# One decoder layer on one core: the same instructions, with the hand-written call order of all five engines changed

### Which function is being tuned?

```python
x = layernorm(x + mamba2(x))                 # 16 heads of 16 channels, state size 64
x = layernorm(x + cross_attention(x, ctx))   # 16 heads of 16, softmax over 77 masked rows
x = layernorm(x + relu(x @ W1 + b1) @ W2 + b2)   # 256 -> 1024 -> 256

# mamba2, per head: logA, X (16), B (64), C (64) = linear / silu(linear) of the head's 16 channels
cum  = cumsum(logA)
A_ss = where(i >= j, exp(cum[i] - cum[j]), 0)
Y    = (A_ss * (C @ B.T)) @ X
out  = (gate * Y) @ W_out.T + b_out
```

### Which lines change?

The five lists are written anew. Every call of the kernel before is there once, with the same instructions, buffers and waits; only positions differ. The written-out fill reaches to tile 11 where it reached to tile 6, TensorE's loop runs over s = 6 to 15 where it ran over 4 to 16, and its pass begins at another call. Calls with numbers outside the tiles (ln3_out(-5), ffn2(-4), tok(32)) do nothing. Since the banks are dealt in the order of TensorE's list, which call inherits whose bank changes too.

```diff
@@ -568,104 +552,187 @@
             tok(1)
             cum(0)
             bc(0, 0)
+            bc(0, 1)
             cum(1)
-            bc(0, 1)
             tok(2)
+            warm(1)
+            ecum(1)
             diff(0, 0)
-            ecum(1)
-            warm(1)
             diff(0, 1)
...
+            diff(5, 0)
+            score(2)
+            pv(0)
+            diff(5, 1)
+            state_in(4)
+            y(4)
+            gate(4)
...
-            for s in range(4, 17):
-                pv(2 * s - 8)
-                diff(2 * s - 3, 0)
-                score(2 * s - 6)
-                ffn1(s - 6, range(6, 8))
-                attn_proj(2 * s - 8)
-                diff(2 * s - 3, 1)
-                state_in(2 * s - 4)
-                y(2 * s - 4)
-                gate(2 * s - 4)
-                tok(2 * s - 1)
-                ffn2(2 * s - 12)
-                bc(s - 1, 1)
-                gmat(2 * s - 3, 0)
-                gmat(2 * s - 3, 1)
...
+            for s in range(6, 16):
+                ecum(2 * s - 3)
                 out_proj(2 * s - 4)
-                ecum(2 * s - 3)
                 ffn2(2 * s - 11)
-                pv(2 * s - 7)
-                state_in(2 * s - 3)
-                state_turn(2 * s - 4)
                 query(2 * s - 5)
                 attn_proj(2 * s - 7)
                 ecum(2 * s - 2)
@@ -673,22 +740,62 @@
                 diff(2 * s - 2, 1)
                 score(2 * s - 5)
                 ffn1(s - 5, range(0, 3))
-                state_turn(2 * s - 3)
-                cum(2 * s - 1)
                 gate(2 * s - 3)
                 inter(2 * s - 3)
                 y(2 * s - 3)
-                inter(2 * s - 2)
                 tok(2 * s)
                 ffn1(s - 5, range(3, 6))
+                state_turn(2 * s - 3)
                 gmat(2 * s - 2, 0)
+                gmat(2 * s - 2, 1)
                 bc(s, 0)
                 cum(2 * s)
                 out_proj(2 * s - 3)
                 query(2 * s - 4)
-                gmat(2 * s - 2, 1)
+                pv(2 * s - 6)
+                inter(2 * s - 2)
+                diff(2 * s - 1, 0)
+                score(2 * s - 4)
+                ffn1(s - 5, range(6, 8))
+                attn_proj(2 * s - 6)
+                diff(2 * s - 1, 1)
+                y(2 * s - 2)
+                state_in(2 * s - 2)
+                tok(2 * s + 1)
+                gate(2 * s - 2)
+                ffn2(2 * s - 10)
+                bc(s, 1)
+                gmat(2 * s - 1, 0)
+                gmat(2 * s - 1, 1)
+                pv(2 * s - 5)
+                state_in(2 * s - 1)
+                cum(2 * s + 1)
+                state_turn(2 * s - 2)
...
+            for s in range(6, 16):
+                cum_top(2 * s - 1)
+                u_top(2 * s - 9)
+                query(2 * s - 5)
+                ecum(2 * s - 2)
+                exp_diff(2 * s - 2, 0)
+                exp_diff(2 * s - 2, 1)
                 hidden(s - 5, range(0, 3))
                 p_soft(2 * s - 5)
                 tok(2 * s)
                 hidden(s - 5, range(3, 6))
+                state_turn(2 * s - 3)
+                bc(s, 0)
                 cum_top(2 * s)
-                bc(s, 0)
                 query(2 * s - 4)
                 o_turn(2 * s - 6)
                 exp_diff(2 * s - 1, 0)
                 hidden(s - 5, range(6, 8))
                 exp_diff(2 * s - 1, 1)
-                u_top(2 * s - 8)
                 p_soft(2 * s - 4)
                 tok(2 * s + 1)
+                u_top(2 * s - 8)
                 bc(s, 1)
-                u_top(2 * s - 7)
                 ecum(2 * s - 1)
+                state_turn(2 * s - 2)
                 o_turn(2 * s - 5)
-                query(2 * s - 3)
-                state_turn(2 * s - 2)
-                ecum(2 * s)
-                exp_diff(2 * s, 0)
-                exp_diff(2 * s, 1)
-                cum_top(2 * s + 1)
-            state_turn(29)
...
+            for s in range(6, 17):
+                ln3_out(2 * s - 12)
                 ln1_stats(2 * s - 4)
+                p_blocks(2 * s - 6, 1)
+                cum_rest(2 * s - 1)
+                state_add(2 * s - 3)
                 ln3_stats(2 * s - 11)
-                p_blocks(2 * s - 6, 1)
-                state_add(2 * s - 3)
-                ln3_out(2 * s - 12)
                 ln1_out(2 * s - 4)
                 ln2_stats(2 * s - 7)
                 x1_blocks(2 * s - 4)
                 soft_sub(2 * s - 5, range(0, 2))
                 soft_sub(2 * s - 5, range(2, 4))
                 ln2_out(2 * s - 7)
-                cum_rest(2 * s - 1)
                 y_decay(2 * s - 3)
                 x2_blocks(2 * s - 7)
                 y_out(2 * s - 3)
                 soft_sum(2 * s - 5)
+                log_a(2 * s)
+                ln3_out(2 * s - 11)
+                a_times_g(2 * s - 2, 0)
+                a_times_g(2 * s - 2, 1)
+                p_blocks(2 * s - 5, 0)
+                ln1_stats(2 * s - 3)
+                p_blocks(2 * s - 5, 1)
+                cum_rest(2 * s)
                 y_decay(2 * s - 2)
-                log_a(2 * s)
-                a_times_g(2 * s - 2, 0)
-                p_blocks(2 * s - 5, 0)
+                ln1_out(2 * s - 3)
+                soft_sub(2 * s - 4, range(0, 2))
+                soft_sub(2 * s - 4, range(2, 4))
+                ln2_stats(2 * s - 6)
+                state_add(2 * s - 2)
+                x1_blocks(2 * s - 3)
+                soft_sum(2 * s - 4)
+                y_out(2 * s - 2)
+                log_a(2 * s + 1)
+                ln2_out(2 * s - 6)
+                ln3_stats(2 * s - 10)
+                x2_blocks(2 * s - 6)
+                a_times_g(2 * s - 1, 0)
+                a_times_g(2 * s - 1, 1)
+                p_blocks(2 * s - 4, 0)
...
             soft_sub(30, range(0, 2))
-            ln3_out(23)
             soft_sub(30, range(2, 4))
-            ln1_stats(31)
             ln2_stats(28)
             ln3_stats(24)
-            ln3_stats(25)
+            y_decay(32)
             ln1_out(31)
             soft_sum(30)
+            n_last(30, range(0, 2))
             ln2_out(28)
             ln3_out(24)
-            n_last(30, range(0, 2))
+            ln3_stats(25)
             x2_blocks(28)
             n_last(30, range(2, 4))
...
 
             eng.memset(St[:, :, :, :, :], 0.0).then_inc(s_zero, 1)
             eng.memset(vb[:, :, :, :, :], 0.0).then_inc(v_zero, 1)
+            split_w(0)
+            x_resid(0)
             decay(0, 0)
             decay(0, 1)
-            x_resid(0)
             decay(1, 0)
+            decay(1, 1)
             ln1_rstd(0)
-            decay(1, 1)
...
+            for s in range(6, 16):
+                h_low(s - 5, 3)
+                decay(2 * s - 1, 1)
                 ln2_rstd(2 * s - 6)
-                decay(2 * s - 1, 0)
+                u_rest(2 * s - 8)
                 soft_norm(2 * s - 4, range(0, 2))
-                decay(2 * s - 1, 1)
+                ln3_rstd(2 * s - 10)
+                soft_norm(2 * s - 4, range(2, 4))
+                x_resid(2 * s - 2)
+                x2_bias(2 * s - 8)
                 x2_bias(2 * s - 7)
-                soft_norm(2 * s - 4, range(2, 4))
+                x1_bias(2 * s - 4)
+                ln1_rstd(2 * s - 2)
+                x_resid(2 * s - 1)
                 u_rest(2 * s - 7)
-                ln3_rstd(2 * s - 10)
-                ln1_rstd(2 * s - 2)
                 ln3_rstd(2 * s - 9)
-                x1_bias(2 * s - 3)
-                x_resid(2 * s - 1)
+                ln2_rstd(2 * s - 5)
                 decay(2 * s, 0)
-                ln2_rstd(2 * s - 5)
                 h_hi(s - 4, 0)
-                x2_bias(2 * s - 6)
                 h_low(s - 4, 0)
+                decay(2 * s, 1)
+                h_hi(s - 4, 1)
                 soft_norm(2 * s - 3, range(0, 2))
                 soft_norm(2 * s - 3, range(2, 4))
-                decay(2 * s, 1)
-                h_hi(s - 4, 1)
                 ln1_rstd(2 * s - 1)
+                h_low(s - 4, 1)
                 h_hi(s - 4, 2)
-                h_low(s - 4, 1)
                 h_low(s - 4, 2)
-                x_resid(2 * s)
+                x1_bias(2 * s - 3)
+                decay(2 * s + 1, 0)
                 h_hi(s - 4, 3)
-                u_rest(2 * s - 6)
-                h_low(s - 4, 3)
-                x1_bias(2 * s - 2)
+            h_low(11, 3)
+            decay(31, 1)
...
@@ -1798,78 +2135,116 @@
                 eng.dma_start(out[128 * n:128 * n + 128, :], res[:, n % 2, :]).then_inc(store[n % 2], DMA)
 
             start()
+            store_out(-4)
+            store_out(-3)
+            start_weights()
+            load_x(2)
+            store_out(-2)
+            load_resid(0)
+            load_resid(1)
+            load_w(0)
+            start_kv()
             rows(0)
-            start_kv()
             rows(1)
-            load_resid(0)
-            start_weights()
```

(154 more changed lines are left out.)

560 lines of the change are left out of this document (385 added, 175 removed).

### Where does the old version spend its time?

The page is one execution under the profiler, slowest core; times in us unless marked ns, Lnnn a source line. Parts: engine busy times, 40 slices in busy tenths (PEclk is TensorE's granted clock), DMA queues, the critical chain, the costliest instruction groups (busy, mean ns, idle before and its releaser), DMA issues.

```text
span 670.1 us, 22057 instructions
## 1 busy us (share of the span) xinstructions
PE 632.9 (94%) x8342; PEld 542.3 (81%) x8342; DVE 553.6 (83%) x1335; ACT 455.1 (68%) x1115; POOL 469.1 (70%) x756
## 2 busy tenths in 40 slices
PE   6989988889999999999999999999999999999897
PEld 4667766668888888888888888888888888899786
DVE  2367778888899898989899898889889898898764
ACT  3967657677778686868678686868678686433332
POOL 1342666667878687787868687787869687879563
PEclk7799998889999999999999999999999999999999
DMA  3422455444344444545345443445345453634201
GB/s 111 175 52 45 119 119 149 118 128 124 97 121 128 128 119 101 127 127 133 110 121 146 110 136 81 129 138 132 101 124 148 104 138 97 158 96 119 48 17 32
DMA packets 86950, 75.54 MB, mean 113 GB/s; under 512 B 44989, under 2 KB 81725, under 8 KB 86845
## 3 DMA queue, kind: packets, MB, share of 16 engines
q1 hardware_dynamic: 86429, 73.85, 41.2%
q10 hardware_dynamic: 416, 0.28, 0.1%
HBM read 41.53 MB, written 31.72 MB: 109 GB/s over the span
## 4 chain that ended last, share of the span: by engine, by line
PE 74%; DVE 12%; ACT 6%; issue 3%; DMA 2%; POOL 1%; SPq 1%; ACTq 0%; POOLq 0%; DVEq 0%
PE bank L520 12%; PE bank L532 11%; PE bank L365 9%; PE bank L309 5%; PE bank L426 4%; PE bank L499 4%; PE bank L468 4%; PE bank L379 3%; PE bank L509 2%; PE bank L486 2%; PE bank L293 2%; PE bank L352 2%; PE bank L321 2%; PE bank L540 2%; PE bank L393 2%
## 5 line engine op out<-in xcount | busy, mean ns | idle before, releaser
L1115 DVE TENSOR_TENSOR E<-bank,E 128x512 f32<-128x512 f32 x128 | 81.8, 680 | 21.2 <-PE bank L365 17.5
L1503 POOL TENSOR_TENSOR P<-P,rc 128x308 f32<-128x308 f32 x120 | 80.8, 700 | 21.0 <-DVE rc L1276 20.9
L1463 POOL TENSOR_SCALAR_AFFINE_SELECT E<-E 128x508 f32<-128x508 f32 x128 | 80.3, 651 | 0.0
L365 PE MATMUL bank<-Cc,Bc 64*128 64x128 f32 x1024 | 72.6, 287 | 3.7 <-DVE cmat L1098 2.7
L818 ACT ACTIVATE E<-bank 128x512 f32<-128x512 f32 x128 | 68.0, 599 | 10.9 <-PE bank L352 10.6
L365 PEld LDWEIGHTS bank<-Cc,Bc 64*128 64x128 f32 x1024 | 63.2, 192 | 14.4 <-issue 5.6
L532 PE MATMUL bank<-w2h,hh 128*128 128x256 f32 x256 | 74.5, 291 | 0.0
L1527 POOL TENSOR_TENSOR hl<-hr,hh 128x512 fp32r<-128x512 f32 x56 | 72.1, 1297 | 0.3
L532 PE MATMUL bank<-w2l,hh 128*128 128x256 f32 x256 | 71.7, 280 | 0.0
L532 PE MATMUL bank<-w2h,hl 128*128 128x256 f32 x256 | 71.7, 280 | 0.0
L897 ACT ACTIVATE hr<-bank,cst 128x256 f32<-128x256 f32 x128 | 54.7, 495 | 18.6 <-PE bank L520 16.7
(11 more groups left out here) (126 smaller groups left out, 1795.5 us busy)
## 6 DMA issues: line engine op xcount, KB each, us to landing
turn_p<-TP SPq DMA_DIRECT2D x120, 160.0 KB, 2.8
PT<-turn_p SPq DMA_DIRECT2D x30, 640.0 KB, 4.2
xr<-in_x SPq DMA_DIRECT2D x32, 128.0 KB, 2.5
out<-res SPq DMA_DIRECT2D x32, 128.0 KB, 2.8
xT<-in_xT SPq DMA_DIRECT2D x15, 256.0 KB, 3.1
turn_x<-xr SPq DMA_DIRECT2D x120, 32.0 KB, 1.8
tT<-turn_x SPq DMA_DIRECT2D x30, 128.0 KB, 2.7
turn_x<-x SPq DMA_DIRECT2D x120, 32.0 KB, 2.0
```

The costliest lines, as they stand in the source:

```text
L365: i = eng.matmul(b_g[n, u, r][:, 128 * q:128 * q + 128], Bc[k, g % 2, 2 * q + u, cols(n)], Cc[k, g % 2, 2 * q + u, cols(n)], start=True, s ...
L1115: eng.tensor_tensor(E[:, h % 4, r, :, :], b_g[n, u, r][:, :].rearrange("p (h t) -> p h t", h=4), E[:, h % 4, r, :, :], ALU.mult).then_inc( ...
L1463: eng.affine_select(out=E[:, h % 4, r, :, 0:127], in_=E[:, h % 4, r, :, 0:127], compare_op=ALU.is_ge, fill=0.0, base=0, pattern=[[0, 4], [ ...
L1503: eng.tensor_tensor(v, v, rc[:, n % 2, 4 * j:4 * j + 4].unsqueeze(2).to_broadcast([128, 4, S]), ALU.mult).then_inc(p_norm, 1)
```

### What were the times without the change?

| | |
|---|---|
| median of 3 runs | 672.87 us (669.32 to 675.18) |
| span of the profiled execution, first to last instruction | 670.1 us |
| busy: TensorE, VectorE, GpSimd, ScalarE | 94%, 83%, 70%, 68% |
| TensorE's granted clock, mean | 0.980 of full speed |

### Faster or slower?

Faster: a run takes 0.87% less time than it did.

The changed kernel takes 667.6 us (median of 12 runs, 663.45 to 669.82) where the kernel before, beside it, takes 673.47 (12 runs, 669.32 to 676.04): ratio 0.9913, 95% interval 0.9884 to 0.9942. That is 5.9 us faster, forecast were 10.4. The profiled execution fell from 670.1 us to 665.9, by 4.2 us.

A forecast was written before the change was run, and what follows sets the result against it. TensorE's work and order bound the steady part, hand-overs between engines the fill; the tail had named waits. Boundaries -6.4, score's wait -1.5, fill -0.7 and tail -1.8 sum to -10.4 us: 662.5 us from 672.87, range 651 to 676.

The forecast's parts named there:

- The boundary's price: TensorE's steady part: each tiling-mode boundary removed saves 0.2 us, 32 of them 6.4 us.
- Their work stays covered: Steady passes: VectorE's and ScalarE's work stays hidden while VectorE's 35 us lies under TensorE's new 37.0 us.
- the takes that it looked up: Steady pass: other bank takes checked eight places back, found ready by 0.4 to 2.5 us, bc(s, 0) by nothing.
- their work is the same: Steady pass: cum_rest, y_decay, ln1_stats and state_add on VectorE and ScalarE only change places, with unchanged work.
- my first rival: Steady passes: VectorE takes over, passes stay at 37.75 us, only fill and tail gain, 670.4 us; chance 0.12.
- Score's wait: Steady part: TensorE's wait at score for ScalarE's exp shrinks by 0.15 us a pass, 1.5 us in ten.
- The fill: Start of the kernel: +1.2 - 1.1 - 0.8 = -0.7 us, between bounds of +5 and -6.
- the rival on the loads: Fill: 3.2 MB of loads ahead of rows(0) delay tile 0, fill up to 5 us late, 668.2 us; chance 0.11.
- the +1.2 us for the warm burst: Fill: ecum(1) now follows TensorE's 3.4 us warm-up burst, making tile 0 1.2 us later.
- Half of the eight boundaries: Fill: eight fewer mode boundaries, worth 1.6 us if TensorE bounds and 0 if not; half, 0.8 us, counted.
- The tail: End of the kernel: both p_turn(30) waits, 0.79 and 1.02 us, go, -1.8 us; bounds 0 and -2.7.
- GpSimd: Steady pass: h_low(g, 3) ready 1.8 us ahead of ffn2, cost 0; rival that it holds ffn2, 684.5 us, chance 0.10.

The follow-up runs named there:

- e4: Changed kernel with SyncE's first part (early loads and row copies) back in the order of the kernel before: 671.63 us, ratio 0.9996.
- b1: Kernel before with only the start of SyncE's queue changed, all first loads ahead of rows(0) to rows(2): 675.07 us, ratio 1.0019.

### Why was the prediction half right?

*The boundary's price: right.* 0.47 and 0.64 us for gate, 1.99 for two gmat (343.88 to 345.87) for 1.98; the Trainium skill (TensorEngine Tiling (Array Packing), Key Properties) says that a change of tiling mode drains the engine, and the trace agrees: 0.17 us a boundary. Undoing one merger on the open side cost most of its price.

*"Their work stays covered": the step that failed.* I set VectorE's 35 us of work against TensorE's 37.0 a pass. That is right for the whole pass (taking 0.7 us of VectorE's work out gave nothing), and says nothing of a stretch. From score to ffn1's fifth product TensorE needs 6.87 us of its own after the change (334.88 to 341.51 + 0.24), and VectorE 7.08: four soft_sub, ln2_out, y_decay, x2_blocks, y_out, in that order. The prediction names the takes that it looked up, and ffn1's of gate's bank is not among them. It also says "their work is the same", and that did not hold in time: ln2_out took 0.76 us in this place for 0.41, with GpSimd's h_low, which the new list puts there, running beside it. With 0.41 y_out would end near 6.73 us behind the score's start, ahead of TensorE's 6.87 (an estimate from these rows; no run moved h_low, so it is not tested). Behind it log_a ends as late, fed by a second chain from the same score: soft_sub, ScalarE's exp (1.23 us), its table load (1.28), the silu of tok. So most of what was saved inside that stretch was given back, and my first rival came true for the first half of a pass, though not by its mechanism. Diff, with what score waits behind it, took another 0.27 us a pass, partly for cum_rest and ScalarE's ec; the rest of that stays open.

*Score's wait: wrong.* 0.15 us a pass was to go; L463 still stands 0.19 us for ec, 0.6 us in four passes where the kernel before had 0.8, and has a new stand of 0.3 us for cum_rest.

*The fill: small as forecast, but by luck.* The loads ran at 307 GB/s, not at 175, which is the mean of a whole slice of the kernel before, and the last landed at 17.7 us. Diff(0, 0) came at 22.65 us directly behind ecum(1), so the rival on the loads was wrong. It is 1.9 us later than in the kernel before (20.71), but y(0) is not later, so the +1.2 us for the warm burst did not come through. Pv(0)'s stand of 2.49 us did go, and query(2)'s of 3.12 came ahead of it, from a queue that I had not followed past stack_v. Half of the eight boundaries was 0.8 us on no evidence: from y(0) on the fill gained nothing until SyncE's queue was put right.

*The tail: open.* In the changed kernel's profile 0.57 of p_turn's 1.81 us of waits was left, and score(30), now directly behind query(30), took 0.71 us more; 0.8 us came of 1.8. But from score(27) to the end other kernels with this tail read 104.4 (e4) to 106.6 us, against 107.3 and 107.2 (b1) with the old one: a gain of 0.6 to 2.9, with the forecast inside.

*GpSimd: right on ffn2, and short.* No ffn2 waits for h_low; ffn2 takes 24.20 us in eight tiles for 24.07. But I asked of h_low only when it is ready, not what it runs beside.

### What carries over to other kernels?

Cover is counted from hand-over to hand-over, not over a pass: an engine that is 89% busy and a bank's last reader that ends 0.3 us late eat a saving as surely as an engine that is full. Look for the next hand-over behind the one you move; two chains from the same event that end together must both be shortened. Moving a call on one engine can lengthen a call on another that it comes to lie beside, so durations are to be read again behind a reordering, here ln2_out's beside h_low. And when a list gets longer in the fill, follow each in-order queue through it: here filling 5 us of idle time in SyncE's queue, with one load moved up, was worth as much as the whole change (0.9913 to 0.9823).
